# Splitting the first embedding of a vision block, and loading it in one transfer per chunk

## Chip, cores and metric

The program runs on all 8 NeuronCores of one Trainium2 chip. Each core has its own eighth of the images and nothing passes between cores. The metric is the device time in microseconds (us) of the slowest core.

## The reference, cut to what matters

64 images of 3x224x224 become 196 patches (14 x 14, 16 pixels square) each of 768 pixels. They are embedded to 256 features, go through one attention step and one gated feed-forward step, each with a layer norm ahead and a sum behind:

```python
patches = patches.reshape(n, h * w, P * P * c)
h = jnp.einsum('npd,ed->npe', patches, W) + b + positional_embedding(DIM)

n = _layernorm(h)
scores = jnp.einsum('bsd,de,bte->bst', n, qk, n) / 16        # causal, softmax
h = h + jnp.einsum('bst,btd,de->bse', attn, n, ov)

x = _layernorm(h);  x_prev = x shifted by one token
r = sigmoid((mu_r * x + (1 - mu_r) * x_prev) @ W_r.T)
k = (mu_k * x + (1 - mu_k) * x_prev) @ W_k.T
h = h + r * (square(relu(k)) @ W_v.T)
```

All values are float32.

## The kernel before

A core has 8 images, worked in four pairs `a` = 0 to 3. A pair has 392 tokens (PAIR), which are the free dimension of most tiles; the 256 features are two groups of 128 partitions (DC = 2, index `m` or `c`). The 768 pixels of a patch are six chunks of 128 partitions (PC = 6, index `n`), taken in three groups `g` of two.

A product of float32 operands is made in one of two ways. `project` and `embed_first` give TensorE the float32 values as they are; a call with 392 columns is then two records in the profile. `three_pass` takes both operands as a high part and a low part, rounded to the type `fp32r`, and adds high x high, high x low and low x high in three passes; a pass is one record. The high part is a copy to that type, the low part is the value less the high part. Both are made ahead, by ScalarE (copies), VectorE or GpSimd. For the embedding they are `WpH`, `WpL` (weight) and `patH`, `patL` (pixels of pairs 1 to 3). Each pair of a projection (Q, O, K, R, V) has parts of its own, such as `hH`, `hL`.

The first embedding, of pair 0, is the exception: `embed_first(n, m)` multiplies chunk `n` with no split. Ahead of it PE runs 16 transposes of an identity (`warm`). The pixels of pair 0 lie in `pix0` to `pix2`, the weight in `Wp`. SyncE (SP) issues their chunks one by one, pixels and weight in turn, twelve transfers, then the columns of bias, position, mu_r and mu_k (`cols`), then the other weights and the pixels of the next pairs. The weights `Wr`, `Wk`, `Wv` later take the place of `Wp`, and the pixels of pair 2 that of pair 0.

Each engine has its whole program written out by hand as a list of calls, in order, with waits on semaphores at the head of each. An engine waits in order: what stands behind a waiting call waits too. `BANKS` says which of the 8 PSUM banks each product uses, and `ENGINES` which engine does each small step: one letter per step (`v` VectorE, `a` ScalarE, `g` GpSimd).

The helpers that matter: `wp_high_part`, `wp_low_part` (weight of the embedding), `patches_high`, `patches_low` (pixels of pairs 1 to 3), `embedding` (from the bank to `hT`, with the bias), `turn_h` (transposes of a pair's tokens, for statistics and `ht`), `chunk_sum` and `mean_columns` (the column means of qk and ov), `variance_x`, `rstd_of_x` (the power, on GpSimd), `line_of_x` (turns the row of rstd), `x2_tokens`, `relu`, `r_low_part`, `gating`.

Of the kernel before, what the change touches and what calls it, by code (L numbers as in the profile page):

```python
# [44 lines left out]
WARM = 16  # L45
# [3 lines left out]
    "E": {0: (1, 2,), 1: (6, 7,), 2: (4, 2,), 3: (0, 1,)},  # L49
    "M": {0: (3, 1,)},  # L50
    "T": {0: (4, 5,), 1: (6, 7,), 2: (5, 3,), 3: (6, 2,)},
    "WX": {0: (5,), 1: (2,), 2: (7,), 3: (6,)},
    "Q": {0: (4, 7,), 1: (4, 5,), 2: (5, 7,), 3: (4, 5,)},
    "S": {0: (6, 2,), 1: (1, 4,), 2: (4, 3,), 3: (1, 2,)},
    "X": {0: (3, 0,), 1: (5, 0,), 2: (7, 1,), 3: (6, 2,)},
    "Z": {0: (1, 2,), 1: (7, 6,), 2: (3, 7,), 3: (4, 5,)},
    "O": {0: (0, 3,), 1: (0, 3,), 2: (3, 7,), 3: (7, 4,)},
    "Y": {0: (4, 5,), 1: (0, 1,), 2: (0, 3,), 3: (7, 5,)},
    "U": {0: (6, 2,), 1: (1, 6,), 2: (2, 6,), 3: (0, 3,)},
    "K": {0: (5, 2,), 1: (0, 4,), 2: (4, 2,), 3: (1, 4,)},  # L60
    "R": {0: (1, 4,), 1: (7, 5,), 2: (7, 5,), 3: (7, 3,)},
    "V": {0: (3, 1,), 1: (1, 6,), 2: (0, 2,), 3: (5, 1,)},
# [4 lines left out]
CARRIED_X = (1, 2, 3)  # L67
HT_RING, Q_RING, GATE_RING = 4, 2, 2
# [4 lines left out]
    "x2_normal": "aaaaaavvaaaaaaaa", "wp_high": "aavaaa", "wp_low": "vggvvg", "pat_high": "vaaaavaaa", "pat_low": "vvvvggggg",  # L73
    "embed_T": "aavvvavv", "ht_done": "vvavvaaa", "q_done": "avavavvv", "p_normal": "aavaavvavvaaaava",
    "pt_done": "vvvvvvaaaaaaaaaa", "z_high": "avavavaa", "prev_r": "aaaavaaa", "prev_k": "aaaavaaa", "relu_done": "aaaaaaaa",
    "kk_done": "aaaaavaa", "result_done": "gvvvgvgv", "ov_high": "a", "ov_low": "g", "added": "gg", "x_row_copied": "a",
    "x_line_copied": "vvv", "w_high": "a-aaa", "w_low": "v-vgv", "h_high": "vaaavaav", "h_low": "vvggvvvg",
    "r_high": "aavvavaa", "r_low": "ggggggvg", "k_high": "vvaavava", "k_low": "ggggvvvv", "kk_high": "vavvavaa",
    "kk_low": "vvgvvvvv",
# [31 lines left out]
def block_kernel(nc, x, Wp, qk, ov, Wr, Wk, Wv, columns, out):  # L111
    with ExitStack() as ctx:
# [96 lines left out]
        def ring(a, g):  # L209
            return (PG * a + g) % RING  # L210
# [65 lines left out]
        def wp_high_part(eng, n):  # L276
            eng.wait_ge(wp_came[n], 16)
            copy(eng, WpH[:, n, :], Wp_w[:, n, :]).then_inc(wp_high.sem(0, n), 1)
# [755 lines left out]
```

## Time and profile before

| | us |
|---|---|
| three runs: lowest, median, highest | 131.90, 132.13, 132.18 |
| the profiled run, as timed | 132.71 |
| its span on the slowest core (core 3) | 130.9 |
| spans of the eight cores | 129.3 to 130.9 |
| mean granted clock of the eight cores | 0.822 to 0.826 |

The span runs from the first to the last instruction of a core. The timed run has 1.8 us around it. The two dies agree to 0.2 us. All times inside the program are counted from the start of core 3's span.

### The profile page before, as it was taken

The numbers are of one execution on the slowest core, as the hardware profiler recorded it, in microseconds if no ns is written. First come the engines' busy times: TensorE is split into PE (matmuls) and PEld (weight loads), VectorE is DVE, ScalarE is ACT, GpSimd is POOL, SyncE is SP. The second block draws the span as 40 slices with busy tenths as digits, with TensorE's granted clock in tenths as the row PEclk, the third lists the DMA queues.
The fourth block names the chain that finished last, engine by engine and source line by source line (L and its number), as shares of the span: only waits on it lengthen the run. The fifth ranks groups of instructions, "written<-read, shape, count | busy, mean of one in ns | idle before, by whom it ended". The sixth has DMA issues, their size and how long they took to land.

```text
span 130.9 us, 2108 instructions; the slowest of 8 cores (129.3 to 130.9 us)
## 1 busy us (share of the span) xinstructions
PE 123.1 (94%) x663; PEld 114.0 (87%) x663; DVE 94.1 (72%) x261; ACT 66.8 (51%) x157; POOL 45.7 (35%) x53
## 2 busy tenths in 40 slices
PE   5999699999999999999999999999999989999970
PEld 5854289999898999999999999999999979899960
DVE  0102199669997655989645886889999999997731
ACT  4212534313960538283550288776399698548410
POOL 5040430487599720033000003336265862403330
PEclk9998888888888888888888888888888888888886
DMA  4999999800000200111100000000000010101213
GB/s 109 195 250 272 324 324 330 293 24 0 3 0 0 52 0 0 10 40 18 29 5 0 0 3 0 5 0 0 0 0 0 0 61 8 61 3 75 109 61 123
DMA packets 5410, 9.11 MB, mean 70 GB/s; under 512 B 754, under 2 KB 3608, under 8 KB 5400
## 3 DMA queue, kind: packets, MB, share of 16 engines
q1 hardware_dynamic: 5400, 8.99, 23.4%
q8 instruction: 5, 0.08, 0.3%
q14 instruction: 5, 0.04, 0.1%
HBM read 7.38 MB, written 1.61 MB: 69 GB/s over the span
## 4 chain that ended last, share of the span: by engine, by line
PE 60%; DVE 21%; DMA 7%; SPq 5%; issue 2%; ACT 2%; POOL 2%; DVEq 0%; ACTq 0%
PE bank L766 13%; PE bank L768 12%; PE bank L767 12%; PE bank L886 8%; PE bank L865 8%; DMA pix<-in_x 7%; PE bank L790 2%; SPq L519 2%; SPq L518 2%; DVE statY L644 2%; PE bank L875 2%; DVE qk L635 2%; DVE rstd_shift L672 2%; POOL rstd L533 2%; DVE xr L710 1%
## 5 line engine op out<-in xcount | busy, mean ns | idle before, releaser
L538 POOL TENSOR_TENSOR rstd_shift<-var_epsY,minus_half 98x4 f32<-98x4 f32 x4 | 4.1, 1021 | 23.5 <-DVE var_epsY L661 23.5
L274 POOL TENSOR_TENSOR xrL<-xr,xrH 128x392 fp32r<-128x392 f32 x7 | 7.2, 1033 | 14.2 <-ACT xrH L268 12.4
L865 PE MATMUL bank<-hT,q 128*98 128x98 f32 (+1 forms) x64 | 11.6, 335 | 0.0
L886 PE MATMUL bank<-PT,ht 98*128 98x196 f32 (+1 forms) x64 | 11.5, 340 | 0.0
L886 PEld LDWEIGHTS bank<-PT,ht 98*128 98x128 f32 x64 | 11.1, 222 | 0.1
L865 PEld LDWEIGHTS bank<-hT,q 128*98 128x98 f32 x64 | 9.6, 192 | 0.4
L813 PE MATMUL bank<-pix,Wp 128*128 128x392 f32 x24 | 9.6, 560 | 0.0
L573 ACT ACTIVATE P<-P,neg_max 98x98 f32<-98x98 f32 (+1 forms) x16 | 6.5, 409 | 5.8 <-DVE neg_max L690 5.7
L533 POOL TENSOR_TENSOR rstd<-var_epsX,minus_half 98x4 f32<-98x4 f32 x4 | 5.0, 1256 | 10.9 <-DVE var_epsX L661 10.9
L813 PEld LDWEIGHTS bank<-pix,Wp 128*128 128x128 f32 x24 | 4.8, 217 | 4.2 <-DMA Wp<-in_tok_W 1.8
L441 ACT ACTIVATE x2t<-bank,rstd_shift 98x256 f32<-98x256 f32 x14 | 7.0, 566 | 1.1 <-DVE rstd_shift L672 1.1
L683 DVE CUSTOM_DVE_ANT_0 P<-bank,row_x,rstd 98x98 f32<-98x98 f32 (+1 forms) x16 | 5.4, 368 | 2.5 <-PE bank L867 2.2
L644 DVE BATCH_NORM_STATS2 statY<-bank 98x6 f32<-98x256 f32 x16 | 6.0, 418 | 1.5 <-PE bank L790 1.5
L723 DVE SCALAR_TENSOR_TENSOR gate<-gate,bank 128x392 f32<-128x392 f32 x8 | 4.5, 557 | 3.6 <-PE bank L768 3.6
L268 ACT ACTIVATE WpH<-Wp 128x256 fp32r<-128x256 f32 x5 | 2.1, 417 | 8.8 <-DMA Wp<-in_tok_W 8.8
L766 PE MATMUL bank<-xrH,w2H 128*128 128x392 f32 x16 | 6.2, 390 | 0.1
L766 PE MATMUL bank<-ZH,ovH 128*128 128x392 f32 x16 | 6.3, 391 | 0.0
L766 PE MATMUL bank<-hH,w0H 128*128 128x392 f32 x16 | 6.2, 389 | 0.0
L274 DVE TENSOR_TENSOR WpL<-Wp,WpH 128x256 fp32r<-128x256 f32 x3 | 1.3, 425 | 6.8 <-ACT WpH L268 6.8
L766 PE MATMUL bank<-kkH,w4H 128*128 128x392 f32 x16 | 6.1, 383 | 0.0
L274 POOL TENSOR_TENSOR pat1L<-pix,pat1H 128x784 fp32r<-128x784 f32 x2 | 3.7, 1859 | 6.9 <-ACT pat1H L268 6.9
L640 DVE BATCH_NORM_STATS2 statX<-bank 98x6 f32<-98x256 f32 x16 | 6.1, 413 | 0.0
(170 smaller groups left out, 399.1 us busy)
## 6 DMA issues: line engine op xcount, KB each, us to landing
pix<-in_x SPq DMA_DIRECT2D x9, 392.0 KB, 9.1
out<-gate SPq DMA_DIRECT2D x8, 196.0 KB, 1.9
pix<-in_x SPq DMA_DIRECT2D x6, 196.0 KB, 4.6
Wp<-in_tok_W SPq DMA_DIRECT2D x6, 128.0 KB, 5.1
row_x<-stored_line_x SPq DMA_DIRECT2D x3, 150.1 KB
qk<-in_attn_qk SPq DMA_DIRECT2D x1, 256.0 KB, 8.1
ov<-in_attn_ov SPq DMA_DIRECT2D x1, 256.0 KB, 9.8
Wp<-in_ffn_W_r SPq DMA_DIRECT2D x1, 256.0 KB, 9.7
```

The source lines that it names most:

```text
L274: return eng.tensor_tensor(o, full, f32(high), ALU.subtract)
L441: (eng.activation(o, i, ACT.Identity, bias=shift, scale=scale) if eng is nc.scalar else eng.tensor_scalar(o, i, scale, shift, ALU.mult, AL ...
L533: pool.tensor_tensor(rstd[a][:], var_eps["X"][a][:], minus_half[:], ALU.pow).then_inc(rstd_x.sem(a), 1)
L573: act.activation(P[a % 2][:, i, b], P[a % 2][:, i, b], ACT.Exp, bias=neg_max[a][:, i, h:h + 1], scale=1.0, accum_out=row_sum[a][:, i, h:h ...
L640: dve.bn_stats(stat["X"][a][:, t, :], bank("T", a, t // 2)[0:TT, (t % 2) * D:(t % 2 + 1) * D]).then_inc(stats_x.sem(a), 1)
L644: dve.bn_stats(stat["Y"][a][:, t, :], bank("Y", a, t // 2)[0:TT, (t % 2) * D:(t % 2 + 1) * D]).then_inc(stats_y.sem(a), 1)
L766: pe.matmul(o, lh, rh, start=first, stop=False)
L767: pe.matmul(o, lh, rl, start=False, stop=False)
L768: return pe.matmul(o, ll, rh, start=False, stop=last)
L813: mm = pe.matmul(bank("E", 0, m)[:, 0:PAIR], Wp_w[:, n, m * 128:(m + 1) * 128], pix[n // 2][:, n % 2, :], start=n == 0, stop=n == PC - 1)
L865: pe.matmul(bank("S", a, i)[0:TT, query_block(h)], q[a % Q_RING][:, c, qs], hT[a][:, c, ks], start=c == 0, stop=False)
L886: mm = pe.matmul(bank("Z", a, m)[:, i * T + k * TT:(i + 1) * T], ht[a % HT_RING][:, 2 * i + k, e], PT[a % 2][:, i, key_block(k)], start=k ...
```

## The change

The first embedding, but for its chunk 0, is made in three passes of halves. For this the pixels of chunks 1 to 5 of pair 0 are split too (`first_high_part`, `first_low_part`), into the tiles `pat`, which pairs 1 to 3 use afterwards; `patches_high` of pair 1 therefore waits for the first embedding.

Pixels of pair 0, weight and the small columns lie side by side in one array `first`, with rows of 392 + 256 + 8 values (2624 bytes) per partition and chunk. One transfer brings a chunk, six in place of thirteen. The pixels of the later pairs are laid out in memory by group. The transfers that later fill the old places of pixels and weight write two pieces per partition (128x2x392, 128x2x256).

The warm-up is 7 products of a tile of zeros, which VectorE sets, in place of 16 transposes of the identity. The order of all engines, the banks and the letters in `ENGINES` are new throughout; of these lists only a few lines are shown.

```diff
-WARM = 16
+WARM = 7
...
+FIRST_SPLIT = (1, 2, 3, 4, 5)
+HEAD_ROW = PAIR + D + 4 * DC
...
-def block_kernel(nc, x, Wp, qk, ov, Wr, Wk, Wv, columns, out):
+def block_kernel(nc, head, x, qk, ov, Wr, Wk, Wv, out):
...
-        cols = sb("cols", [128, 4, DC])
+        first = sb("first", [128, PC, HEAD_ROW])
+        cols = first[:, 0, PAIR + D:HEAD_ROW].rearrange("p (k c) -> p k c", c=DC)
...
-        Wp_w = sb("Wp", [128, PC, D])
+        Wp_w = first[:, :, PAIR:PAIR + D]
...
-        pix = [sb(f"pix{k}", [128, 2, PAIR]) for k in range(RING)]
+        pix = [first[:, 2 * k:2 * k + 2, 0:PAIR] for k in range(PG)] + [sb(f"pix{k}", [128, 2, PAIR])[:] for k in range(PG, RING)]
+        warm_tile = sb("warm_tile", [128, 128])
...
+        def first_high_part(eng, n):
+            eng.wait_ge(first_came[n], 16)
+            copy(eng, pat[n // 2][0][:, n % 2, :], pix[n // 2][:, n % 2, :]).then_inc(first_high.sem(0, n), 1)
+
+        def first_low_part(eng, n):
+            eng.wait_ge(*first_high.done(0, n))
+            subtract(eng, pat[n // 2][1][:, n % 2, :], pix[n // 2][:, n % 2, :], pat[n // 2][0][:, n % 2, :]
+                     ).then_inc(first_low.sem(0, n), 1)
+
         def patches_high(eng, a, g):
             eng.wait_ge(*pix_came(a, g))
-            if a >= 2:
+            if a >= 1:
                 for m in range(DC):
                     eng.wait_ge(*embedded[m].done(a - 1, g))
...
-                sp.dma_start(pix[ring(a, g)][:], x[a, :, 2 * g:2 * g + 2, :]).then_inc(pix_came(a, g)[0], 16)
+                sp.dma_start(pix[ring(a, g)][:], x[a - 1, g]).then_inc(pix_came(a, g)[0], 16)
...
             for n in range(PC):
-                sp.dma_start(pix[n // 2][:, n % 2, :], x[0, :, n, :]).then_inc(first_came[n], 16)
-                sp.dma_start(Wp_w[:, n, :], Wp[:, n, :]).then_inc(wp_came[n], 16)
-            sp.dma_start(cols[:], columns).then_inc(cols_came, 16)
-            weight(0); patches(1, 0); patches(1, 1); weight(1); patches(1, 2); patches(2, 0); patches(2, 1); weight(2)
+                sp.dma_start(first[:, n, :], head[n]).then_inc(first_came[n], 16)
+            patches(1, 0); patches(1, 1); patches(1, 2); weight(0); weight(1); patches(2, 0); patches(2, 1); weight(2)
...
             def columns_ready():
-                dve.wait_ge(cols_came, 16)
+                dve.wait_ge(first_came[0], 16)
...
+            dve.memset(warm_tile[:], 0.0).then_inc(warm_made, 1)
...
-                    pe.transpose(o[:, 0:128], ident[:], ident[:])
+                    pe.matmul(o[:, 0:128], warm_tile[:], warm_tile[:], start=True, stop=True)
+
...
             def embed_first(n, m, *free):
                 wait(pe, *free)
-                pe.wait_ge(wp_came[n], 16)
                 pe.wait_ge(first_came[n], 16)
+                if n in FIRST_SPLIT:
+                    pe.wait_ge(*wp_low.done(0, n))
+                    pe.wait_ge(*first_low.done(0, n))
+                    e = slice(m * 128, (m + 1) * 128)
+                    mm = three_pass(bank("E", 0, m)[:, 0:PAIR], (WpH[:, n, e], WpL[:, n, e]),
+                                    [part[:, n % 2, :] for part in pat[n // 2]], n == 0, n == PC - 1)
+                    if n % 2:
+                        mm.then_inc(embedded[m].sem(0), 1)
+                    return
                 mm = pe.matmul(bank("E", 0, m)[:, 0:PAIR], Wp_w[:, n, m * 128:(m + 1) * 128], pix[n // 2][:, n % 2, :],
                                start=n == 0, stop=n == PC - 1)
...
+            pe.wait_ge(warm_made, 1)
+            warm(psum[WARM_BANK], WARM)
             pe.wait_ge(ident_made, 1)
-            warm(psum[WARM_BANK], WARM)
...
+    beside = np.broadcast_to(columns.reshape(1, 128, 4 * DC), (PC, 128, 4 * DC))
+    first = [np.ascontiguousarray(np.concatenate([patches[core, 0], W.reshape(PC, 128, D), beside], axis=2))
+             for core in range(CORES)]
-            wp_low_part(pool, 1); wp_low_part(pool, 2); wp_low_part(pool, 5); chunk_sum(pool, 0); chunk_sum(pool, 1)
+            wp_low_part(pool, 0); hidden_low(pool, 0, 1); patches_low(pool, 2, 0); patches_low(pool, 2, 1); rstd_of_x(0)
+            patches_low(pool, 3, 0); rstd_of_x(1); weight_low_part(pool, 0); patches_low(pool, 3, 1); weight_low_part(pool, 3)
...
+            mean_columns(0); mean_columns(1); embed(1, 2, 0); embed(2, 0, 1); embed(2, 0, 0, ht_done.done(0, 0)); turn_h(1, 0)
+            turn_h(1, 1); embed(2, 1, 0); embed(2, 2, 0); row_of_x(0); embed(2, 1, 1); embed(3, 0, 0); line_of_x(1)
+            embed(2, 2, 1); embed(3, 0, 1); turn_h(2, 0); turn_h(2, 1); embed(3, 1, 0); project_q(0, 0); project_q(0, 1)
```

Three places of the orders follow. The first is PE at the end of the first embedding. `bank1` and `bank2` take its two halves, `hT0` is its result, `bank6` and `bank3` belong to pair 1. Before:

```order
L813 MATMUL bank1<-pix2,Wp 128x392 [waits first_came5,wp_came5]
L813 MATMUL bank2<-pix2,Wp 128x392 [waits first_came5,wp_came5]
L807 MATMUL bank3<-chunks_added,average 128x256 [waits added_g,average_made]
L790 MATMUL bank4<-ident,hT0 98x128 [waits embed_T_a]
L790 MATMUL bank4<-ident,hT0 98x128 x3
L790 MATMUL bank5<-ident,hT0 98x128 [waits embed_T_a]
L790 MATMUL bank5<-ident,hT0 98x128 x3
L766 MATMUL bank6<-pat0H,WpH 128x392 [waits pat_low_v,wp_low_g,wp_low_v]
```

And now:

```order
L781 MATMUL bank1<-pat2L,WpH 128x392
L782 MATMUL bank1<-pat2H,WpL 128x392
L780 MATMUL bank2<-pat2H,WpH 128x392
L781 MATMUL bank2<-pat2L,WpH 128x392
L782 MATMUL bank2<-pat2H,WpL 128x392
L780 MATMUL bank3<-pat0H,WpH 128x392
L781 MATMUL bank3<-pat0L,WpH 128x392
```

The mean of qk's columns and the eight turns stood between the first embedding and pair 1's; now pair 1's first call follows at once.

The second is VectorE from its start to the first pixels of pair 1 (`pix3`). Before:

```order
L274 TENSOR_TENSOR WpL<-Wp,WpH 128x256 [waits wp_high_a]
L268 CAST WpH<-Wp 128x256 [waits wp_came2]
L274 TENSOR_TENSOR WpL<-Wp,WpH 128x256 [waits wp_high_a] x2
L618 TENSOR_TENSOR cols<-cols 128x2 [waits columns_came]
L620 TENSOR_SCALAR rest<-cols 128x2 x2
L268 CAST pat0H<-pix3 128x784 [waits pix_came3]
```

And now, from chunk 3 on (chunks 1 and 2 have a cast and two subtractions like chunk 5):

```order
L273 CAST WpH<-first 128x256 [waits first_came3]
L279 TENSOR_TENSOR WpL<-first,WpH 128x256 [waits wp_high_v]
L279 TENSOR_TENSOR pat1L<-first,pat1H 128x392 [waits first_high_a]
L273 CAST WpH<-first 128x256 [waits first_came4]
L279 TENSOR_TENSOR WpL<-first,WpH 128x256 [waits wp_high_v]
L279 TENSOR_TENSOR pat2L<-first,pat2H 128x392 [waits first_high_a]
L273 CAST pat2H<-first 128x392 [waits first_came5]
L279 TENSOR_TENSOR pat2L<-first,pat2H 128x392 [waits first_high_v]
L279 TENSOR_TENSOR WpL<-first,WpH 128x256 [waits wp_high_a]
L273 CAST pat0H<-pix3 128x784 [waits embedded1,embedded0,pix_came3]
```

Four instructions of 256 columns stood there; now there are fifteen for the chunks, and pat0H waits for PE too.

The third is VectorE ahead of the first gate (`gate0<-gate0,bank`). Before:

```order
L268 CAST xrH<-xr0 128x392 x2
L271 TENSOR_SCALAR previous_k<-bank2,rest 128x2x195
L271 TENSOR_SCALAR previous_r<-bank2,rest 128x2x195
L672 TENSOR_TENSOR rstd_shift3<-neg_mean3,rstd_shift3 98x4
L723 SCALAR_TENSOR_TENSOR gate0<-gate0,bank3 128x392
```

And now:

```order
L273 CAST xrH<-xr0 128x392
L684 TENSOR_TENSOR rstd_shift3<-neg_mean3,rstd_shift3 98x4
L276 TENSOR_SCALAR previous_r<-bank6,rest 128x2x195
L276 TENSOR_SCALAR previous_r<-bank2,rest 128x2x195
L279 TENSOR_TENSOR xrL<-xr0,xrH 128x392 x2
L735 SCALAR_TENSOR_TENSOR gate0<-gate0,bank4 128x392
```

The low parts of `xr` came from GpSimd and are VectorE's now, ahead of the gate. Further up VectorE also gets two `x2t` and a `relu`, and gives a `ZH` and an `xkH` to ScalarE.

## Rows read from the trace of the kernel before

**Rows 1.** The page, busy us, share of the span and instructions of each engine

```profile
PE 123.1 (94%) x663; PEld 114.0 (87%) x663; DVE 94.1 (72%) x261; ACT 66.8 (51%) x157; POOL 45.7 (35%) x53
```

**Rows 2.** Waits of PE: line, releaser, us in total, times, longest

```profile
PE bank L807 <- POOL chunks_added L286: 1.2, 1, 1.2
```

**Rows 3.** Timeline of PE, 0 to 20 us: start, us, engine, line, operation, tiles, shapes

```profile
1.56 3.68 PE L801 MATMUL bank<-ident 128*128 128x128 f32 x16 [1.56 <-POOL ident L543]
5.03 9.62 PE L813 MATMUL bank<-pix,Wp 128*128 128x392 f32 x24
15.89 0.79 PE L807 MATMUL bank<-chunks_added,average 128*128 128x256 f32 x2 [1.24 <-POOL chunks_added L286]
16.51 1.22 PE L790 MATMUL bank<-ident,hT 128*98 128x128 f32 x8
17.96 0.46 PE L766 MATMUL bank<-pat0H,WpH 128*128 128x392 f32 x1 [0.24 <-DVE pat0L L274]
...
18.46 0.37 PE L768 MATMUL bank<-pat0H,WpL 128*128 128x392 f32 x1
18.66 0.37 PE L766 MATMUL bank<-pat0H,WpH 128*128 128x392 f32 x1
```

**Rows 4.** Timeline of ACT, 0 to 24 us, what starts as data lands

```profile
6.31 0.42 ACT L268 ACTIVATE WpH<-Wp 128x256 fp32r<-128x256 f32 x1 [2.39 <-DMA Wp<-in_tok_W]
...
12.73 0.42 ACT L268 ACTIVATE WpH<-Wp 128x256 fp32r<-128x256 f32 x1 [1.32 <-DMA Wp<-in_tok_W]
...
17.21 0.86 ACT L268 ACTIVATE pat1H<-pix 128x784 fp32r<-128x784 f32 x1 [1.31 <-DMA pix<-in_x]
```

**Rows 5.** Timeline of DVE, 0 to 24 us

```profile
11.44 0.42 DVE L274 TENSOR_TENSOR WpL<-Wp,WpH 128x256 fp32r<-128x256 f32 x1 [1.16 <-ACT WpH L268]
...
16.09 0.57 DVE L268 CAST pat0H<-pix 128x784 fp32r<-128x784 f32 x1 [1.98 <-DMA pix<-in_x]
16.58 0.36 DVE L268 CAST hH<-hT 128x392 fp32r<-128x392 f32 x1
16.85 0.97 DVE L274 TENSOR_TENSOR pat0L<-pix,pat0H 128x784 fp32r<-128x784 f32 x1
17.74 1.04 DVE L274 TENSOR_TENSOR hL<-hT,hH 128x392 fp32r<-128x392 f32 x2
```

**Rows 6.** Timeline of SP's queue, 0 to 4 us

```profile
1.65 0.42 SPq L518 DMA_DIRECT2D pix<-in_x  x1
2.11 0.43 SPq L519 DMA_DIRECT2D Wp<-in_tok_W  x1
```

**Rows 7.** Timeline of DVE, 16 to 110 us, small instructions

```profile
36.42 0.98 DVE L651 TENSOR_TENSOR mean_gapX<-statX 98x4 f32<-98x4 f32 x1
37.32 0.15 DVE L652 SCALAR_TENSOR_TENSOR m_epsX<-statX 98x4 f32<-98x4 f32 x1
37.44 1.22 DVE L656 SCALAR_TENSOR_TENSOR mean_gapX<-mean_gapX 98x4 f32<-98x4 f32 x1
...
94.20 0.96 DVE L659 TENSOR_SCALAR neg_mean<-minus_mean_twiceY 98x4 f32<-98x4 f32 x1
```

**Rows 8.** Timeline of POOL, 26 to 42 us

```profile
34.27 1.87 POOL L274 TENSOR_TENSOR pat1L<-pix,pat1H 128x784 fp32r<-128x784 f32 x1 [1.65 <-ACT pat1H L268]
...
37.34 1.29 POOL L274 TENSOR_TENSOR w3L<-Wp,w3H 128x512 fp32r<-128x512 f32 x1
38.93 2.00 POOL L533 TENSOR_TENSOR rstd<-var_epsX,minus_half 98x4 f32<-98x4 f32 x1 [0.30 <-DVE var_epsX L661]
```

**Rows 9.** Stretches: busy us (instructions) per engine, PEclk, DMA share, GB/s

```profile
9.00:12.00 3.00, 3.00 (x10) 1.34 (x9) 0.85 (x2) 0.83 (x2) 0.00 (x0) 0.90 0.98 269
...
15.00:18.00 3.00, 1.87 (x11) 1.48 (x11) 1.91 (x4) 1.65 (x3) 0.72 (x1) 0.81 0.99 339
...
80.00:90.00 10.00, 10.00 (x67) 9.89 (x64) 8.06 (x25) 7.51 (x19) 3.81 (x4) 0.81 0.01 2
...
87.00:110.00 23.00, 22.61 (x127) 21.42 (x126) 22.67 (x56) 17.20 (x39) 12.45 (x12) 0.81 0.02 9
```

## What the change does to the time: the prediction

> **What bounds the kernel now.** I read the page first. TensorE (PE) is busy for 94% of the span [rows 1]. Next I read PE's waits: behind its start the largest is 1.2 us, for the sum of qk's chunks [rows 2]. PE's timeline of the first 20 us shows where that wait lies, and what stands around it. From 5.03 to 14.65 it runs the first embedding, 24 records of 128x392 for 12 calls. It then stands until 15.89, turns the tokens of pair 0 until about 17.6, and waits 0.24 us for pat0L [rows 3]. From 17.96 on nothing holds it for long. So the span is made of two parts: a head of 17.96 us, set by transfers, and 113 us that PE fills with work at a granted clock of 0.81. The question is how much earlier PE reaches full work, and whether the other engines can follow.
>
> What sets the head are the arrivals. ScalarE (ACT) starts on a chunk of the weight the moment it lands, chunk 1 at 6.31 and chunk 5 at 12.73 [rows 4]. Between them are four steps of 1.60 us for 324 KB each. Pair 1's first pixels land at 16.09, since VectorE (DVE) starts pat0H then [rows 5]. The second group of pixels starts on ACT at 17.21 [rows 4], 1.12 us later for 392 KB. So a long row (3136 bytes) costs 2.86 ns a KB and the pairs of short ones (1568 and 1024 bytes, 1296 in the mean) 4.94.
>
> **The change, part by part.**
>
> *Arrivals.* Six issues replace thirteen. An issue takes 0.4 us, and the second chunk's two left at 1.65 and 2.11 [rows 6]; now the second chunk leaves at about 1.2. In place of 6.31 I take 5.8 for its landing (bounds 5.3 and 6.3, as it may be the start of the transfers and not the issue that holds it). A row is now 2624 bytes. Between 4.94 at 1296 and 2.86 at 3136, the straight line gives 3.44 ns a KB, so 1.13 us for 328 KB; the bounds are 0.94 (long row) and 1.62 (no gain). Chunk 5 lands at 5.8 + 4 x 1.13 = 10.3, bounds 9.1 and 12.8. Pair 1's first pixels follow 1.2 later, at 11.5.
>
> *Splitting.* Chunks 1 to 5 now have to be split into halves before PE may use them, pixels too. ACT takes one high part of each. DVE is left with a cast of 128x392 (0.36), a subtraction of 128x392 (0.52) and one of 128x256 (0.42) [rows 5]; in chunks 3 and 4 its cast is the smaller one, of the weight. That is 1.30 us of busy time at most. In a row the instructions overlap: 16.58 to 16.85 for the cast, and 1.04 for two subtractions of 0.52 or more [rows 5]. So I count 1.1, and 0.1 for the waits between them: 1.2 a chunk. That is more than the 1.13 between arrivals, so DVE ends the head and not the queue: 5.8 + 5 x 1.2 = 11.8. Bounds: 11.3 (landing at 5.3), and 12.8 + 1.3 = 14.1 (slow transfers).
>
> *TensorE.* Ten calls of fp32 become thirty single passes. A record of a pass starts 0.20 us after the last (18.46, 18.66 [rows 3]), so a chunk costs 6 x 0.20 = 1.2 where 4 records of 0.40 cost 1.6. That is 2 us less work in all, and it lies under the arrivals. Chunk 5 runs from 11.85 to 13.05. DVE meanwhile makes pat0H and pat0L for pair 1 (0.49 and 0.89 from start to start [rows 5]), from 11.8 to 13.2. PE begins embed(1, 0, 0) at 13.25, where it began at 17.96. Ahead of that it has done less: the two turns (1.05 us, 16.51 to 17.6) and the mean (0.53, its two records of 15.89 to 16.51) come later now. The equal point is 13.25 + 1.6 = 14.85, and the gain 17.96 - 14.85 = **3.1 us**. The wait for qk's sum (1.2) is in that: the sum now comes after five calls of embed, so qk, landing about 14.5, is long there.
>
> *Warm-up.* Seven fp32 products replace sixteen transposes. A transposed record took 0.213 us (16 in 3.68 with the tail of the last [rows 3]); a product has two, so 14 x 0.213 = 3.0 us. They start after DVE's memset at about 1.0 and end at 4.0, when chunk 0 is there. Nothing lost.
>
> *Behind the head.* The placement of nearly everything changes, and I price three places. (1) line_of_x(1) needs rstd1. Ahead of it PE has twelve calls of embed, two pairs of turns, two means and a row: 13.25 + 14.4 + 2.1 + 1.1 + 0.4 = 31.2. DVE gets pair 1's first turned tokens eight calls, three turns and both means behind 13.25, at 25.5. Four statistics and a copy take at most 5 x 0.5 (the pace of the 392 wide rows [rows 5]), the variance 2.4 (small steps took 0.98 and 1.22 beside GpSimd [rows 7]) and GpSimd's power 2.0 [rows 8]: 32.4 at the worst, some 29.5 without the slow rows. So a wait of 0 to 1.2. (2) Right behind it on GpSimd (POOL) are w0L (as w3L, 1.29) and pat1L of pair 3 (1.87 [rows 8]), which PE needs two calls and a pair of turns later, at 34.7; the worst case is 35.6. (3) From 87 to 110 DVE is busy 22.67 of 23 us [rows 9], so extra work there counts. By the orders, DVE gets two x2t (0.5 each), a relu (0.5) and two xrL (0.5 each) ahead of the first gate, and gives away a ZH and an xkH (0.75): 1.8 us more. PE, on the other hand, asks for that gate two products later, which is 0.8 + 1.2 = 2.0 us at 0.2 a pass [rows 3]. That about cancels. For the three together I take 0.7 us lost, bounds -0.5 (PE loses less than the 1 us or so it loses now) and 3.
>
> **Sum.** The profiled run took 132.71. 132.71 - 3.1 + 0.7 = 130.3. The median of the runs, 132.13, lies 0.58 below the profiled one; so 129.7.
>
> **Where a rule meets the rows.** DVE's small instructions of 0.15 us took 0.96, 0.98 and 1.22 when GpSimd was at work [rows 7]. The Trainium skill ("SBUF — State Buffer", "SBUF: two separate sides") says that the two share a pair of ports under an exclusive lock, so that whichever comes second stands still for the other's whole instruction. By that rule the shift of low parts from GpSimd to DVE (ov, xr) also takes locks away, and the 0.7 would be nearer to 0; where DVE subtracts beside GpSimd, it would be more. The trace agrees on the mechanism; the sum goes by the rows.
>
> **The rivals.**
>
> *PE's clock falls in the gaps.* PE now works 1.0 to 1.2 us per chunk and waits up to 1.3 ahead of chunk 1 (DVE's first halves at 7.0). For: before, the array never stood in its first embedding for long. Against: after the 1.24 us without work at 14.65, the turns run at once at the full pace of that stretch [rows 3]. At 1.2 GHz a pass takes 0.33, six take 2.0, and PE needed from 1.56 until about 6 to get out of that. Chunks 1 and 2 would end at 9.0 and 11.0, chunk 5 at 14.5, embed(1, 0, 0) starts there: 1.25 us lost, 130.9. The skill speaks against the change here ("TensorE: Matmul & The Clock Gate", "HAM oscillation — how this bites in real kernels"): a product that waits for data between short bursts can find its clock halved again at each. By that, repeated in every chunk, the head would end at about 7.0 + 5 x 2.0 = 17, no earlier than 17.96 less 1; the row of 1.24 us speaks against it.
>
> *The transfers don't get faster.* With 1.62 a chunk from 6.3, chunk 5 lands at 12.8 and is split at 14.1; pair 1's halves are there at 15.5. Equal point 17.1, gain 0.9, with the 0.7 behind: 131.9. For: all eight cores read at once, and 0.98 of the queues' time was taken already at 269 GB/s [rows 9], so waiting for memory and not the rows' length may set the pace. Against: with long rows the same share moved 339 [rows 9].
>
> *Nothing is lost behind the head.* 132.13 - 3.1 - 0.2 = 128.8.
>
> *VectorE becomes the bound from 87 us on (slower than before).* If PE's later request for the gates does not help, the 1.8 us count in full. If beside that the locked rows double (0.8 each above their 0.15, as at 94.20 [rows 7]; with four of them more, 3.2 us), 5.0 are lost against 3.1 won: 132.13 + 1.9 = 134.0. It decides from the point at which DVE's stretch grows by more than 3.4 us. For: DVE never rests there. Against: it rests 1.9 us between 80 and 90 [rows 9], and xr's low parts leave GpSimd.
>
> *The change does not do what it says* is out: the orders show one transfer per chunk and three passes per call.
>
> **How the numbers follow.** Forecast case (gain 3.1 less 0 to 2 behind): 129.0 to 131.0, chance 0.52. Nothing lost, or transfers at their best: 127.8 to 129.0, 0.14. Clock falls: 130.9, 0.10. Transfers no faster: 131.2 to 132.3, 0.12, of which 0.05 within 0.2% (131.9 to 132.4; 0.2% is about what these runs can tell from no change). DVE as bound: 132.4 to 134, 0.12, of which 0.01 counts as the same. So the range is 128.2 to 132.1, with some 0.07 left out below and 0.13 above. Faster 0.83, same 0.06, slower 0.11.
>
> **What would show it.** Chunk 5 lands at 10.3 and its WpL ends at 11.8 (arrivals right). DVE without rest from 5.8 to 13.2 (DVE ends the head). embed(1, 0, 0) starts at 13.25. Passes 0.16 or 0.20 apart in the head, not 0.33 (clock). PE's waits behind 14 us sum to 1 to 2 us, the largest for rstd and pat1L near 30. The forecast is wrong if embed(1, 0, 0) starts after 15, or if PE waits more than 3 us in all behind it.

## The result and the profile after

| | before | after |
|---|---|---|
| median of 4 runs | 132.12 us (131.90 to 132.18) | 124.83 us (124.68 to 124.99) |
| profiled run, its span | 132.71, 130.9 | 124.70, 122.6 |
| mean granted clock, 8 cores | 0.822 to 0.826 | 0.978 to 0.995 |

The ratio is 0.946, interval [0.943, 0.949]. The forecast was 129.7 with a range of 128.2 to 132.1, so the kernel is faster than the range allows. The table's last row points to the cause. The kernel before loses its clock near 10 us and stays at 0.81 ([rows 9], core 3); the changed kernel keeps it.

The page after, PE's line of busy time, and in the 40 slices its busy tenths and granted clock:

```profile
PE 108.4 (88%) x671; PEld 101.2 (83%) x671; DVE 96.6 (79%) x269; ACT 66.7 (54%) x163; POOL 45.7 (37%) x50
...
PE   6948879992977999999999999998998979979970
...
PEclk9999999999999999999999999999999999999997
```

Against [rows 1] PE does 8 more records in 14.7 us less busy time. It is now busy 88% and not 94%: it waits more, and still ends earlier. Stretches as in [rows 9], the first two of them new, after (start:end, length, busy us of PE, PEld, DVE, ACT, POOL, then PEclk):

```profile
27.00:39.00 12.00, 8.57 (x53) 7.58 (x50) 9.66 (x23) 4.04 (x7) 7.28 (x4) 1.00 0.07 9
39.00:87.00 48.00, 47.05 (x337) 46.20 (x338) 36.81 (x135) 29.22 (x90) 13.89 (x13) 1.00 0.05 9
87.00:110.00 23.00, 20.90 (x124) 19.23 (x122) 21.63 (x52) 18.71 (x41) 13.77 (x12) 1.00 0.08 27
```

The head of the changed kernel on PE, to be read against [rows 3]:

```profile
1.06 3.36 PE L815 MATMUL bank<-warm_tile 128*128 128x128 f32 x14 [1.06 <-DVE warm_tile L737]
4.47 1.79 PE L836 MATMUL bank<-first 128*128 128x392 f32 x4
7.75 0.42 PE L780 MATMUL bank<-pat0H,WpH 128*128 128x392 f32 x1 [1.49 <-DVE WpL L279]
8.00 0.34 PE L781 MATMUL bank<-pat0L,WpH 128*128 128x392 f32 x1
8.18 0.34 PE L782 MATMUL bank<-pat0H,WpL 128*128 128x392 f32 x1
...
14.93 0.42 PE L780 MATMUL bank<-pat0H,WpH 128*128 128x392 f32 x1 [0.35 <-DVE pat0L L279]
...
16.89 0.62 PE L804 MATMUL bank<-ident,hT 128*98 128x128 f32 x4 [0.65 <-ACT hT L390]
...
30.59 0.45 PE L780 MATMUL bank<-pat2H,WpH 128*128 128x392 f32 x1 [2.17 <-DVE pat2L L279]
```

A pass starts 0.18 us after the last, not 0.20. embed(1, 0, 0) starts at 14.93 and not at 17.96, and ahead of it lie 1.6 us less of other work, as the prediction reckoned. So the head (all that lies ahead of embed(1, 0, 0)) gave 17.96 - 14.93 - 1.6 = **1.4 us** of the 7.3, with a lowered clock from 10 us on in the one kernel and a full one in the other. What lands is read on ACT, whose casts start with the data (chunks 1 to 5, against [rows 4]):

```profile
6.34 0.42 ACT L273 ACTIVATE WpH<-first 128x256 fp32r<-128x256 f32 x1 [4.11 <-DMA first<-in_first]
8.03 0.42 ACT L273 ACTIVATE WpH<-first 128x256 fp32r<-128x256 f32 x1 [1.27 <-DMA first<-in_first]
9.45 0.53 ACT L273 ACTIVATE pat1H<-first 128x392 fp32r<-128x392 f32 x1 [1.00 <-DMA first<-in_first]
10.72 0.53 ACT L273 ACTIVATE pat2H<-first 128x392 fp32r<-128x392 f32 x1 [0.74 <-DMA first<-in_first]
11.75 0.42 ACT L273 ACTIVATE WpH<-first 128x256 fp32r<-128x256 f32 x1 [0.49 <-DMA first<-in_first]
```

And the end of the head on DVE, with the two large subtractions of pat2L that come later. PE waits for the second at 30.59:

```profile
12.75 0.42 DVE L279 TENSOR_TENSOR WpL<-first,WpH 128x256 fp32r<-128x256 f32 x1
13.20 0.57 DVE L273 CAST pat0H<-pix 128x784 fp32r<-128x784 f32 x1
13.81 0.98 DVE L279 TENSOR_TENSOR pat0L<-pix,pat0H 128x784 fp32r<-128x784 f32 x1
...
17.80 1.81 DVE L279 TENSOR_TENSOR pat2L<-pix,pat2H 128x784 fp32r<-128x784 f32 x1
...
27.93 2.61 DVE L279 TENSOR_TENSOR pat2L<-first,pat2H 128x784 fp32r<-128x784 f32 x1
```

PE's waits after, the ones above 0.6 us that are not the warm-up's (us in total, times, longest):

```profile
PE bank L780 <- DVE pat2L L279: 2.2, 1, 2.2
PE bank L780 <- DVE WpL L279: 1.9, 2, 1.5
PE bank L930 <- ACT x2t L455: 1.1, 2, 0.7
...
PE bank L780 <- POOL pat1L L279: 0.8, 1, 0.8
PE bank L804 <- DVE h2T L714: 0.8, 2, 0.6
PE bank L865 <- POOL rstd L545: 0.8, 1, 0.8
PE bank L804 <- ACT hT L390: 0.7, 1, 0.7
```

So two questions go to the chip. What is the change worth where both kernels have the same clock? And which part of it keeps the clock up? The theories: **A**, the fp32 products of the first embedding bring the lowered clock on, and three passes don't; **B**, the warm-up does it (products of zeros in place of transposes); **C**, the gaps in PE's head do it; **D**, nearly all of the gain is the clock, and the state of the chip decides it; **E**, the new orders behind the head do it.

### The profile page after: what moved, and what is told of

Read it like the earlier page. It is cut to its first block and busy times, and to the rows that moved or that the text cites. A ratio compares the mean times of both kernels' runs of the same rounds, so it can differ in the third digit from the quotient of the medians.

```text
span 122.6 us, 2138 instructions; the slowest of 8 cores (121.6 to 122.6 us)
## 1 busy us (share of the span) xinstructions
PE 108.4 (88%) x671; PEld 101.2 (83%) x671; DVE 96.6 (79%) x269; ACT 66.7 (54%) x163; POOL 45.7 (37%) x50
## 5 line engine op out<-in xcount | busy, mean ns | idle before, releaser
L496 POOL TENSOR_TENSOR gate<-gate,h2T 128x392 f32<-128x392 f32 x5 | 6.0, 1208 | 12.4 <-DVE gate L735 12.4
L279 POOL TENSOR_TENSOR hL<-hT,hH 128x392 fp32r<-128x392 f32 x4 | 4.2, 1058 | 16.9 <-DVE hH L273 11.9
L888 PE MATMUL bank<-hT,q 128*98 128x98 f32 (+1 forms) x64 | 9.7, 297 | 0.0
L909 PE MATMUL bank<-PT,ht 98*128 98x196 f32 (+1 forms) x64 | 9.5, 301 | 0.0
L273 ACT ACTIVATE ht<-bank 98x512 f32<-98x512 f32 x5 | 2.9, 589 | 9.7 <-DVE statX L652 9.7
L780 PE MATMUL bank<-pat2H,WpH 128*128 128x392 f32 x16 | 6.0, 375 | 2.2 <-DVE pat2L L279 2.2
L780 PE MATMUL bank<-pat1H,WpH 128*128 128x392 f32 x16 | 6.0, 373 | 1.3 <-POOL pat1L L279 0.8
L780 PE MATMUL bank<-pat0H,WpH 128*128 128x392 f32 x14 | 5.0, 359 | 1.8 <-DVE WpL L279 1.5
L780 PE MATMUL bank<-xkH,w3H 128*128 128x392 f32 x16 | 5.6, 351 | 0.6 <-DVE xkL L279 0.6
L714 DVE TENSOR_TENSOR h2T<-bank,hT 128x392 f32<-128x392 f32 x8 | 4.5, 560 | 2.0 <-PE bank L782 2.0
```

The source lines that it names most:

```text
L279: return eng.tensor_tensor(o, full, f32(high), ALU.subtract)
L496: eng.tensor_tensor(o, o, h2T[a][:, c, :], ALU.add).then_inc(result_done.sem(a, c), 1)
L780: pe.matmul(o, lh, rh, start=first, stop=False)
L888: pe.matmul(bank("S", a, i)[0:TT, query_block(h)], q[a % Q_RING][:, c, qs], hT[a][:, c, ks], start=c == 0, stop=False)
L909: mm = pe.matmul(bank("Z", a, m)[:, i * T + k * TT:(i + 1) * T], ht[a % HT_RING][:, 2 * i + k, e], PT[a % 2][:, i, key_block(k)], start=k ...
```

## The experiments

The runs were made on several chips, and these differ in what they do to the same kernel. That turned out to be the main finding, so the table comes first. A core's clock is "full" near 1.00 (2.4 GHz) and "lowered" near 0.81 in the stretches of a profile. A core is counted as lowered if its mean granted clock is under 0.90. The ratio is to the kernel before on the same chip.

| chip | kernel before: median, executions with a lowered core | kernels run beside it |
|---|---|---|
| 0 | 132.01, 18 of 18 | after_again, before_again, b3 |
| 3 | 132.16, 3 of 3 | e1 |
| 8 | 124.35, 0 of 20 | a1, a2, b1, b2 |
| 4 | 124.4, 0 of 22 | c1 to c4 |
| 11 | 124.45, 0 of 31 | d1 to d4 |
| 0, later | 131.81, 2 of 3 (the third: 123.78) | f1 |
| 15 | 124.40, 2 of 17 (132.17 and 129.71) | g1 |

**1. The same two kernels again, and the transfers alone (chip 0).** No edit in the first two. b3 is the kernel before with the merged array:

```diff
-                sp.dma_start(pix[n // 2][:, n % 2, :], x[0, :, n, :]).then_inc(first_came[n], 16)
-                sp.dma_start(Wp_w[:, n, :], Wp[:, n, :]).then_inc(wp_came[n], 16)
-            sp.dma_start(cols[:], columns).then_inc(cols_came, 16)
+                sp.dma_start(first[:, n, :], head[n]).then_inc(first_came[n], 16)
```

> The changed kernel once more, unchanged, beside the kernel before on the same chip. Theory D (the 7 us of the first comparison are a matter of the chip's clock, which was 0.81 when the kernel before was timed and full when the changed one was): with both at the full clock the changed kernel takes 124.5 to 125.5 and the one before 124 to 125, ratio 1.00 to 1.01. Theory A (the kernel before brings the clock down and the changed one does not): ratio near 0.946 again, before at 132.

> The kernel before, unchanged, to have its profile in the state of the clock in which this chip runs, and the spread of two equal programs. Theory D: clock near 1.0 over the whole span, 124 to 125 us, ratio 1.00 within 0.3%. Theory A: clock 0.81 from 10 us, 132 us.

> The kernel before with one part of the change alone: pixels of pair 0, weight and columns in one array, one transfer per chunk; the first embedding stays float32, orders and warm-up stay. My prediction's step on the arrivals: chunk 5 lands about 2 us earlier (10.3 to 10.7 in place of 12.7), pair 1's first pixels likewise, so the time falls by 1 to 2 us at either clock. Rival: arrivals come no earlier, or the split of qk's columns is late next: 0 within 0.3 us.

after_again: 124.97, ratio 0.9467 [0.945, 0.9485], no core lowered in 5 executions. before_again: 131.98, 0.9981 [0.9953, 1.0008], lowered in 10 of 10. b3: 131.56, 0.996 [0.9942, 0.9978], lowered in 7 of 7; the 1 to 2 us expected of it did not come. The granted clock of the profiled executions (core or die, span, mean clock), before_again and then after_again:

```profile
die 0 (median of its cores): 129.6 us, clock 0.827
die 1 (median of its cores): 129.6 us, clock 0.830
```

```profile
die 0 (median of its cores): 122.9 us, clock 0.997
die 1 (median of its cores): 122.3 us, clock 0.986
```

And b3 where the clock goes down, in stretches:

```profile
6.00:10.00 4.00, 4.00 (x12) 2.21 (x12) 0.50 (x2) 0.83 (x2) 1.46 (x2) 1.00 0.97 275
10.00:14.00 4.00, 4.00 (x12) 2.22 (x11) 0.86 (x5) 0.83 (x2) 1.41 (x2) 0.82 1.00 305
```

So the chip's state alone does not decide (one half of D): on one chip, in the same comparison, the one kernel is lowered every time and the other never. And the one transfer per chunk is not what does it; it brings 0.45 us, at the lowered clock.

**2. Single parts, on chips that lower neither kernel (8 and 4).** a1 and c1 are the changed kernel with fp32 products for chunks 1 to 5 (all halves and waits stay; FIRST_THREE is empty):

```diff
                 if n in FIRST_SPLIT:
                     pe.wait_ge(*wp_low.done(0, n))
                     pe.wait_ge(*first_low.done(0, n))
+                if n in FIRST_THREE:
                     e = slice(m * 128, (m + 1) * 128)
```

b1 and c2 are the kernel before with the three passes alone (that same block in its embed_first, the halves of the pixels on ACT and DVE). a2 and c3 are the changed kernel with the sixteen transposes, b2 and c4 the kernel before with the seven products of zeros:

```diff
-                    pe.transpose(o[:, 0:128], ident[:], ident[:])
+                    pe.matmul(o[:, 0:128], warm_tile[:], warm_tile[:], start=True, stop=True)
```

> The changed kernel with one thing undone: the first embedding multiplies chunks 1 to 5 as float32 again (4 records of about 0.33 us per chunk in place of 6 of 0.18), with all halves still made and all waits kept. Theory A (float32 products of 392 columns at full speed bring the chip to lower the granted clock): the clock goes to 0.81 at about 10 us as before, and the time is 129 to 132. Theory B (the warm-up decides, zeros against the identity): clock stays near 0.99, 124.8 to 125.5. Theory C (gaps of PE in the head keep the clock up): PE is busy for 1.3 of every 1.3 us of a chunk here, so the clock falls as under A, only less surely.

> The kernel before with one part of the change alone: chunks 1 to 5 of the first embedding are split and multiplied in three passes; transfers, warm-up and the orders otherwise as before. Theory A: the clock stays near 0.99, and the time falls to 122 to 127. Theory B: the clock goes to 0.81 at 10 us, the time stays within 1 us of 132. Theory C: PE has 1.1 us of work for every 1.6 us between arrivals, so the clock stays up as under A.

> The changed kernel with the old warm-up: 16 transposes of the identity after GpSimd has made it, in place of 7 products of zeros. Theory B: the clock goes to 0.81, the time to 129 to 132. Theories A and C: the clock stays near 0.99, the time 124.5 to 125.5.

> The kernel before with the new warm-up alone, 7 products of zeros. Theory B: clock near 0.99 and 122 to 126. Theories A and C: clock 0.82, 131.5 to 132.3.

> Once more, for a chip on which the kernel before runs at 0.81: the changed kernel with float32 products for chunks 1 to 5, halves and waits kept. Theory A (float32 products of 392 columns at full speed early on bring the clock down): 0.81 from 10 to 14 us, 130 to 132 us. Theories B (the warm-up) and E (the order of the work behind the head, with more waits of PE): clock near 0.99, 125.2. On a chip on which the kernel before takes 124.4 it tells nothing again.

> Once more, for a chip on which the kernel before runs at 0.81: the kernel before with three passes in the first embedding alone. Theory A: clock near 0.99, 124.5 to 125.5 as on the first chip. Theories B and E: 0.81 from 10 to 14 us, 131.5 to 132.5.

> Once more, for a chip on which the kernel before runs at 0.81: the changed kernel with 16 transposes of the identity as its warm-up. Theory B: 0.81, 130 to 132. Theories A and E: near 0.99, 125.4.

> Once more, for a chip on which the kernel before runs at 0.81: the kernel before with 7 products of zeros as its warm-up. Theory B: near 0.99, 124.3. Theories A and E: 0.81, 131.5 to 132.2.

| kernel | chip 8 | chip 4 |
|---|---|---|
| changed, fp32 products (a1, c1) | 125.20, 1.0073 [1.005, 1.0095] | 125.15, 1.0044 [0.9991, 1.0097] |
| before, three passes (b1, c2) | 125.04, 1.0047 [1.0016, 1.0078] | 124.75, 1.0029 [0.998, 1.0079] |
| changed, transposes (a2, c3) | 125.42, 1.009 [1.0054, 1.0125] | 125.11, 1.0045 [1.0014, 1.0077] |
| before, products of zeros (b2, c4) | 124.25, 1.0005 [0.9984, 1.0025] | 124.52, 1.0009 [0.9978, 1.004] |

Here the kernel before takes 124.4 and not 132, so nothing is told about A, B, C and E. But the whole gain is gone: at full clock no variant beats the kernel before by more than the noise, and those of the changed kernel are slower by 0.4 to 0.9%.

One execution stands out. Of c4's eight, one took 130.34 with the four cores of one die at 0.87, and another had the other die at 0.93 to 0.94. The kernel before was never under 0.96 there in 22. So chip 4 can lower a kernel with the old fp32 products too, only rarely; of the 19 executions of a variant with the halves and the waits for them (c1 to c3) none fell below 0.96. That is too few to tell them apart.

**3. The changed kernel where neither is lowered, and both named parts together (chip 11).** d1 is a1, d2 is b1, d4 the changed kernel. d3 is b3 with b1's edit: three passes and one transfer per chunk, with the warm-up and all orders of before.

> The changed kernel with fp32 products for chunks 1 to 5 (all halves and waits kept). If the kernel before runs at about 132 us on this chip (clock 0.81 to 0.83): by theory A (the fp32 products of the first embedding bring the lowered clock on) it is lowered too and takes about 132; by the other theories it stays at full clock and takes 125 to 126, ratio about 0.95. If the kernel before runs at 124.4 here, this one takes 125.1 (ratio 1.004) as on the two chips before, and tells nothing of the clock.

> The kernel before with only the first embedding's products made three passes. Where the kernel before takes 132: by theory A it stays at full clock and takes about 125, ratio 0.95; by B (warm-up), C (the order and density of the head as a whole) or E (the order behind the head) it takes about 132, ratio 1.00. Where the kernel before takes 124.4: 124.7 to 125.0.

> The kernel before with both things that the change is called for, three passes in the first embedding and one transfer per chunk; its own warm-up and its own orders. Where the kernel before takes 132: about 124.5 to 125 (0.945) if the two parts of the head are what keeps the clock up (A, or A and C together), about 131.5 if the new orders behind the head do (E) or the warm-up (B). Where the kernel before takes 124.4: the head ends earlier than in either part alone, 124.0 to 124.6.

> The changed kernel itself, once more beside the kernel before. Where the kernel before takes 132: 124.9, ratio 0.946. Where the kernel before runs at full clock and takes 124.4: by theory D (nearly all of the gain is the clock) 124.8 to 125.1, ratio 1.003 to 1.006; if the head's gain of 1.4 us were kept it would be 123.0, ratio 0.989.

d1: 125.16, 1.0049 [1.0021, 1.0077]. d2: 125.27, 1.0045 [1.0015, 1.0076], 0.3 above what was expected. d3: 124.78, 1.0023 [0.9989, 1.0057], 0.2 above. d4: 125.22, **1.0054 [1.0026, 1.0083]**. Where neither is lowered, the changed kernel is 0.5% slower. The sizes agree: the lowered clock costs the kernel before 132.12 - 124.45 = 7.7 us (across chips; on chip 0 later, single executions of it lie 8.0 and 8.1 apart), and the change gives back 0.7 of them. That makes 7.0 where 7.3 were measured; the 0.3 between them is no more than the changed kernel differs from chip to chip (124.83, 124.97, 125.22).

Where the 0.7 goes can be read from two traces at full clock, of the slowest core of each. b2 stands for the kernel before (its ratio was 1.0005). In b2 the pixels of pair 1 come late and PE waits for them:

```profile
14.94 0.67 PE L810 MATMUL bank<-chunks_added,average 128*128 128x256 f32 x2 [0.81 <-POOL chunks_added L288]
15.44 1.04 PE L793 MATMUL bank<-ident,hT 128*98 128x128 f32 x8
17.60 0.42 PE L769 MATMUL bank<-pat0H,WpH 128*128 128x392 f32 x1 [1.12 <-DVE pat0L L276]
```

Two later marks, the turns of h2T and the products of kkL, in the groups of records (min/median/max ns, first and last start in us). b2, then after:

```profile
L793 PE MATMUL bank<-ident,h2T x32: 271/273/317, 68.8 to 90.1; 128*98 128x128 f32 x32
...
L770 PE MATMUL bank<-kkL,w4H x16: 339/342/347, 94.3 to 117.9; 128*128 128x392 f32 x16
```

```profile
L804 PE MATMUL bank<-ident,h2T x32: 270/273/318, 70.4 to 91.6; 128*98 128x128 f32 x32
...
L781 PE MATMUL bank<-kkL,w4H x16: 338/342/345, 96.5 to 118.4; 128*128 128x392 f32 x16
```

From embed(1, 0, 0) to the first h2T b2 takes 68.8 - 17.6 = 51.2 us, and the changed kernel 70.4 - 14.9 = 55.5. The turns and the mean that it does after embed(1, 0, 0), and b2 before, are 0.5 + 1.0 of that. So the head gains 17.60 - 14.93 - 1.5 = 1.2, the middle loses 4.3 - 1.5 = **2.8**, between the first and the last h2T it is 21.3 and 21.2, and the last part gains 27.8 - 26.8 = 1.0. Together 0.5 lost, as the last products show (118.4 and 117.9). The middle's loss is in PE's waits. After has pat2L 2.2, pat1L 0.8, rstd 0.8 and hT 0.7 there, 4.5; b2 has

```profile
PE bank L793 <- DVE hT L379: 1.2, 1, 1.2
...
PE bank L845 <- POOL rstd L535: 0.7, 1, 0.7
```

1.9. The difference of 2.6 covers nearly all of it.

The other cores of the two traces say the same of the middle, and less of the head. embed(1, 0, 0) starts at 16.1 to 17.6 in b2 (mean 16.7) and at 14.2 to 15.3 in the changed kernel (mean 14.9), so the head gains only 1.8 - 1.5 = 0.3 in the mean. The middle takes 51.2 to 51.3 us and 54.5 to 55.5 (mean 55.0), so it loses 2.2; the last part gains 1.0 on every core.

"Not lowered" is not quite an equal clock either. In d4's ten executions 35 of the 80 core spans have a mean clock under 0.989, and they take 122.5 us in the mean. The other 45 take 121.9, as do the 248 of the kernel before beside it, none of which is under 0.989. So part of the loss may be stretches at half clock, one of which is shown below (under the rival of the clock in the gaps). It is not shown as their cost: in the profile of after the five cores with such a stretch take only 0.2 more in the mean than the other three.

**4. Both named parts on a chip that lowers the kernel before (chip 3).** e1 is d3 once more.

> The kernel before with three passes in the first embedding and one transfer per chunk, its own warm-up and orders, for its clock where the kernel before is lowered to 0.81. There, by theory A (the fp32 products bring the lowered clock on) the granted clock stays above 0.97 and the time is 124.5 to 125 (0.945); by B (warm-up) or E (the new orders behind the head) the clock is 0.82 to 0.84 and the time 131 to 132, since the one transfer alone took 131.6 at 0.83. Where the kernel before takes 124.4, it takes 124.8 again.

e1: 124.81 beside 132.16, ratio 0.9446 [0.9313, 0.9579]. All eight cores of the kernel before are lowered in all 3 executions, none of e1 in 2. The cores of e1 and core 0's stretches:

```profile
die 0 (median of its cores): 121.6 us, clock 0.993
die 1 (median of its cores): 121.5 us, clock 0.997
```

```profile
6.00:10.00 4.00, 2.82 (x9) 1.38 (x8) 1.42 (x4) 1.70 (x5) 1.29 (x2) 1.00 0.94 275
10.00:14.00 4.00, 3.74 (x21) 3.77 (x22) 3.61 (x8) 1.83 (x5) 1.68 (x3) 1.00 0.96 299
```

b3 differs from e1 by the three passes alone, and it was lowered in 7 of 7. So the three passes with their splitting, added to it, are enough to keep the clock, as far as two executions show. The warm-up (B) and the new orders (E) are not needed for it: e1 has the old ones. One reservation: b3 and e1 ran on two chips, each beside a kernel before that was lowered every time. The passes also bring gaps: PE is busy 2.82 and 3.74 of 4 us here, where core 0 of b3 has 4.00 and 4.00 (its other cores 3.44 to 4.00 in the first of the two). A and C stay together so far. A small gap is no protection: cores 0 and 7 of the kernel before are busy 3.44 and 3.38 of the 4 us from 6 to 10, and are at 0.83 and 0.82 from 10 to 14.

**5. The changed kernel without the passes (chip 0 again, and 15).** f1 and g1 are a1 again.

> The changed kernel (its warm-up, transfers and orders) with fp32 products for chunks 1 to 5, for its clock where the kernel before is lowered to 0.81. There, by theory A it is lowered as well, clock about 0.82 and 131 to 133 us; if the passes are only one of several things that keep the clock up (the gaps of the head, C, or the orders, E), it stays above 0.97 and takes 125.2. Where the kernel before takes 124.4: 125.2, nothing new.

> The changed kernel with fp32 products for chunks 1 to 5, once more, in more executions, because in the last comparison the kernel before was itself lowered on one pair of cores only, and not in every execution. Where the kernel before is lowered on all cores (132 us): by theory A this one is lowered as well, about 131 to 133 us, in all or nearly all executions; by C or E (the gaps of the head, or the orders) it takes 125.2 at a clock above 0.97 in all of them. Where the kernel before takes 124.4 at full clock, 125.2 and nothing new.

f1: 124.99 and 125.86, no core lowered in 2 executions. g1: 125.18, ratio 1.0067 [1.004, 1.0095] to the executions of before at full clock, none lowered in 12. But chip 0 was not what it had been: beside f1 the kernel before kept its clock once and was lowered on one pair of cores twice, and on chip 15 it was lowered in 2 of 17. If f1 and g1 were as prone to it as the kernel before, the chance to see none would, by an estimate from these counts, be (1/3)^2 = 0.11 and (15/17)^12 = 0.22, together 0.02. That speaks against A, that it is the fp32 products as such. It leaves C, but B and E as well: e1 shows that the new warm-up and orders are not needed beside the passes, not that they do nothing without them. And PE's gaps in f1 are few and early. Its stretches on core 0 are

```profile
6.00:10.00 4.00, 2.98 (x7) 1.04 (x7) 2.85 (x8) 1.18 (x3) 0.00 (x0) 1.00 0.93 272
10.00:14.00 4.00, 4.00 (x13) 2.19 (x12) 3.65 (x9) 1.13 (x3) 0.00 (x0) 1.00 0.95 313
```

Behind 10 us it is as busy as b3. On the eight cores of f1 PE is busy 2.01 to 3.55 of the 4 us from 6 to 10, the upper end no less than on cores 0 and 7 of the kernel before. So which part of the change keeps the clock up stays open: the products, the gaps, or more than one thing. PE's gaps were not tried by themselves.

**Which version to take.** None of those run beats the kernel before on every chip. d3/e1 comes nearest: 124.8 where the kernel before takes 132.2, and 124.78 where it takes 124.45, which can't be told from no change. The changed kernel takes 125.22 there.

## Why the prediction was wrong, point by point

- **The step that failed** is the split of the span into "a head of 17.96 us" and "113 us that PE fills with work at a granted clock of 0.81". The second number was carried over to the changed kernel as if it belonged to the chip. It belonged to this kernel on this chip: 7.7 us hung on it, more than on all terms of the sum. [Rows 9] had the hint: 0.90 in the stretch from 9 to 12 and 0.81 from 15 on, so the clock came down inside the very stretch that the change rebuilds. No rival had it staying up. That the clock could only get worse, as in the first rival, was an assumption. That the forecast "faster" came true is luck: of the 2.4 us that the sum forecast, nothing is left where neither kernel is lowered, and the changed kernel is 0.7 slower there. How it would do with its own clock lowered no run shows, since it never was.
- **Arrivals.** Chunk 1 landed at 6.34 and not at 5.8, so it is not the issue that holds it (before: 6.31). Its followers came 1.69, 1.42, 1.27 and 1.03 apart, 1.35 in the mean: inside the bounds of 0.94 to 1.62, but not the 1.13 taken. Chunk 5 landed at 11.75 and not at 10.3. The line drawn through the row lengths gave too much; it leaves out that the first steps are slower than the later ones. In b3, with the same transfers, chunk 5 landed at 12.03, 0.7 before the 12.73 of the kernel before.
- **Splitting.** DVE ended chunk 5 at 13.17, 1.42 after its landing, and took 1.2 to 1.3 a chunk: the size was right. Until chunk 4 it waited for data, so the queue set the pace for longer than forecast.
- **TensorE.** Chunk 5 started at 13.27 (forecast 11.85), embed(1, 0, 0) at 14.93 (13.25), with 0.35 us of wait for pat0L. The gain of the head was 1.4 and not 3.1: the term was mis-sized by the 1.4 us of chunk 5's landing, and a little more. A small misreading beside it: the mean's two records take 0.62 us by [rows 3] (15.89 to 16.51), where 0.53 was taken.
- **Warm-up.** It ends at 4.42, forecast 4.0, and chunk 0 starts at 4.47. Nothing lost, as said, and b2 and c4 agree (1.0005, 1.0009).
- **Behind the head.** Forecast were waits of 1 to 2 us; measured were 7.5 in all without WpL's and the warm-up's. The criterion "if PE waits more than 3 us in all behind it" was met. Most of that goes with the clock: PE is faster and the others are not, and b2, with the old orders, waits 7.3 in all without its warm-up (x2t 2.1, hT 1.2), where the kernel before at its lowered clock waits 1.8. Of the three places priced, line_of_x(1) cost 0.8 (forecast 0 to 1.2) and pat1L 0.8. The third, DVE from 87 us, did not lose: the last part was 1.0 faster at full clock. The largest was not in the list: pat2L of pair 2, 2.17 us at 28.4. This step moved from POOL to DVE, behind the centring of qk. ACT had pat2H ready at 25.27; DVE took it up at 27.93. In size, the work behind the head cost 1.1 to 1.7 us at full clock (2.2 or 2.8 in the middle, less 1.1 behind it) and not 0.7. ACT's row:

```profile
24.41 0.86 ACT L273 ACTIVATE pat2H<-first 128x784 fp32r<-128x784 f32 x1 [1.64 <-PE bank L782]
```

- **The rule on the ports.** The same subtraction of 128x784 took 0.98 us on DVE alone (13.81) and 1.81 and 2.61 while POOL was subtracting too (17.63 to 18.78 and 27.76 to 29.71, below). The Trainium skill ("SBUF — State Buffer", "SBUF: two separate sides") has the two engines exclude each other at a shared pair of ports for a whole instruction. The trace agrees. The prediction used it on small instructions and hoped for less waiting. It said that DVE beside GpSimd would pay more, and gave that no price; the moved large one paid it in full.

```profile
17.63 1.15 POOL L279 TENSOR_TENSOR hL<-hT,hH 128x392 fp32r<-128x392 f32 x1 [11.90 <-DVE hH L273]
...
27.76 1.95 POOL L279 TENSOR_TENSOR pat0L<-pix,pat0H 128x784 fp32r<-128x784 f32 x1 [1.41 <-ACT pat0H L273]
```

- **The rival of the clock in the gaps** was real in other places. It was a fall to half clock (1.2 GHz), not to 0.81. On core 2 of d3 PE stood 3.0 us in two waits for WpL, and then ran its passes 0.33 us apart, at half clock, for some 3 us of the head. Core 2 of e1 kept its clock through waits of 1.58, 0.69 and 1.71, and the changed kernel's core 0 through 1.49 and 0.37, so the length of the waits alone does not tell. Behind the head all eight cores of the changed kernel waited 2.2 us for pat2L; on five of them half the clock (1.2 GHz) followed, on the other three it did not. The five cores took 122.0 to 122.6 us, the three 121.6 to 122.6: a core that lost time there waited less later (for POOL's pat1L 0.2 on core 3, 0.8 on core 0). Core 3 of after, start and wait:

```profile
29.77 0.45 PE L780 MATMUL bank<-pat2H,WpH 128*128 128x392 f32 x1 [2.18 <-DVE pat2L L279]
...
30.56 0.53 PE L780 MATMUL bank<-pat2H,WpH 128*128 128x392 f32 x1
30.89 0.53 PE L781 MATMUL bank<-pat2L,WpH 128*128 128x392 f32 x1
```

- **The other rivals.** Transfers no faster: no, but b3 shows how little they bring alone, 0.45 us. Nothing lost (its sum takes off 0.2 that no row gives): no, as above. DVE as the bound: no; it is busy 21.63 of 23 us from 87 to 110 where it was 22.67.

## What to carry to other kernels

Read the granted clock of each stretch as a result of the kernel, not as a constant: ask what the clock does if the stretch in which it falls is rebuilt, and give that a case of its own with its price: here passes 0.201 us apart in place of 0.178. Over 113 us of PE's work, if all of it went by that, this is an estimate of 13 us, of which 7.7 came out; PE's waits of 1.8 and 7.3 us (before and b2) account for about the rest. Compare a change also on a chip that leaves the clock of both kernels alone; a gain of 5% here was a loss of 0.5% there. And where a planner moves a large step to another engine's queue, look at what stands ahead of it there and who works beside it, however small the step looks in the difference.

## What the hardware showed that was not expected

- The lowered clock belongs to the kernel and the chip together. Chips 8, 4 and 11 ran 73 executions of the kernel before, on all eight cores, with none at 0.82; chip 3, and chip 0 at first, lowered it in 21 of 21. It changes with time as well: chip 0 later lowered it in 2 of 3. The Trainium skill ("TensorE: Matmul & The Clock Gate", "Seeing it yourself") says to budget 13/16 of the full clock, 1.95 GHz, for dense products on all cores. Chip 3's eight cores at 0.82 to 0.83 agree with it; the three other chips do not, and neither do e1 and the changed kernel on the chips that lower.
- It comes in pairs of cores (0 and 1, 2 and 3, ...). On chip 0 only 6 of the 18 executions had all eight cores lowered; in the others two or three pairs were, and the rest ran at 0.99 to 1.00, but for one pair at 0.90. The pairs do not fall together: in the profile of before_again cores 2 and 3 are at 0.81 and 0.83 from 10 to 12 us, cores 0 and 1 at 1.00 and 0.99 until 14 us and at 0.81 to 0.82 from there. The same page and section of the Trainium skill have a whole die at a time; the pairs differ from that. One pair is enough for the whole cost, since the slowest core is timed: 131.81 with cores 0 and 1 at 0.83, and 123.78 with none, both on chip 0 later.
- Higher clock, smaller gain: from 0.81 to 1.00 is 23%, but a pass of 128x392 came only 13% closer to the next (0.201 to 0.178 us). And from 39 to 87 us PE is busy 47.05 of 48 us in the kernel that keeps its clock, and 47.86 of 48 in the one that has lost it before (the line below): the load behind the head does not bring the fall on in the changed kernel.

```profile
39.00:87.00 48.00, 47.86 (x299) 46.46 (x298) 34.68 (x133) 24.74 (x75) 11.26 (x10) 0.81 0.06 11
```
